# Table stores of a graph convolution moved from SyncE's stream into ScalarE's, two stores behind its copies

**Profile.** How to read it: one execution, slowest core, us unless ns; L and a number is a source line. 1 busy time by engine, 2 the same in 40 slices (tenths; PEclk the granted TensorE clock), 3 DMA queues, 4 the chain that set the end, 5 groups by cost and what they waited for, 6 DMA issues and landing times.

```text
span 1975.2 us, 29491 instructions
## 1 busy us (share of the span) xinstructions
PE 1600.7 (81%) x6571; PEld 813.1 (41%) x6571; DVE 1041.9 (53%) x3400; ACT 996.7 (50%) x2898; POOL 1481.7 (75%) x1567
## 2 busy tenths in 40 slices
PE   4798999899989847787888988988999988745445
PEld 4343444343333235555544553543434434322223
DVE  5532354454444147777756763764856747224332
ACT  3787555455555487777755763654735635000001
POOL 7777777777777777777777777777777777777774
PEclk9999999999999955555566557558666587756556
DMA  9799999999999612222121221211211111122112
GB/s 175 289 395 398 398 402 395 399 395 395 396 398 396 244 45 49 49 55 49 49 50 37 55 48 33 48 44 32 50 43 39 48 33 38 32 64 50 26 27 80
DMA packets 148577, 308.68 MB, mean 156 GB/s; under 512 B 52012, under 2 KB 52295, under 8 KB 148078
## 3 DMA queue, kind: packets, MB, share of 16 engines
q1 hardware_dynamic: 84242, 233.16, 30.8%
q0 software_dynamic: 49568, 50.86, 11.3%
q10 hardware_dynamic: 14588, 22.76, 4.1%
HBM read 80.28 MB, written 226.35 MB: 155 GB/s over the span
## 4 chain that ended last, share of the span: by engine, by line
POOL 40%; issue 13%; PE 1%; ACT 1%; DVE 0%; DMA 0%; DVEq 0%; ACTq 0%
POOL shared L642 40%; ACT res L788 0%; PE zps L1240 0%; ACT res L775 0%; DMA shared<-z_table,idx_all 0%; PE aps L1455 0%; PE aps L1433 0%; ACT acc L816 0%; DVE acc L1127 0%; PE mps L1472 0%; PE aps L1472 0%; PE aps L1240 0%; PE aps L1415 0%; DVE zst L1137 0%; PE zps L1369 0%
## 5 line engine op out<-in xcount | busy, mean ns | idle before, releaser
L642 POOL DMA_INDIRECT shared<-z_table,idx_all x1021 | 970.4, 950 | 311.5 <-issue 308.5
L614 POOL DMA_INDIRECT acc<-in_x,idx_all x520 | 498.3, 958 | 158.6 <-issue 158.6
L788 ACT ACTIVATE res<-res,hw 128x64 f32<-128x64 f32 x1056 | 357.0, 426 | 181.0 <-DVE hw L1191 178.7
L1144 DVE TENSOR_SCALAR shared<-iota,rel_all,wgt_all 128x36 f32<-128x36 f32 (+9 forms) x1035 | 306.6, 327 | 207.7 <-PE aps L1415 86.3
L1283 PE MATMUL zps<-wp,res 128*128 128x512 bf16 x1395 | 328.2, 381 | 15.5 <-DVE zst L1019 7.0
L1415 PE MATMUL zps<-shared 128*64 128x52 f32 (+9 forms) x1026 | 194.2, 315 | 89.3 <-DMA shared<-z_table,idx_all 80.1
L1415 PE MATMUL aps<-shared 128*64 128x36 f32 (+9 forms) x1016 | 189.5, 315 | 91.6 <-DMA shared<-z_table,idx_all 81.6
L679 ACT ACTIVATE zst<-zps 128x512 f32<-128x512 f32 (+1 forms) x332 | 190.5, 597 | 135.8 <-DMA z_table<-zst 118.9
L1433 PE MATMUL mps<-wp,res 128*128 128x160 f32 (+4 forms) x432 | 208.5, 589 | 51.8 <-ACT res L788 51.8
L1415 PEld LDWEIGHTS zps<-shared 128*64 128x64 f32 x1026 | 123.1, 190 | 274.7 <-DMA shared<-z_table,idx_all 173.7
L1415 PEld LDWEIGHTS aps<-shared 128*64 128x64 f32 x1016 | 120.0, 191 | 276.1 <-DMA shared<-z_table,idx_all 150.4
(11 more groups left out here) (225 smaller groups left out, 1497.0 us busy)
## 6 DMA issues: line engine op xcount, KB each, us to landing
z_table<-zst SPq DMA_DIRECT2D x388, 512.0 KB, 6.8
wp<-z_table SPq DMA_DIRECT2D x1536, 0.2 KB
head_rows<-acc SPq DMA_DIRECT2D x66, 256.0 KB, 6.5
res<-head_rows ACTq DMA_DIRECT2D x64, 256.0 KB
shared<-z_table,idx_all POOLq DMA_INDIRECT x1021, 2.4
acc<-in_x,idx_all POOLq DMA_INDIRECT x520, 5.5
wp<-z_table ACTq DMA_DIRECT2D x256, 0.2 KB
zst<-in_x ACTq DMA_DIRECT2D x12, 256.0 KB
```

Of the source, the lines that this page charges most:

```text
L614: e.indirect_dma_start(out=ring[:, b % NRING, i, :], out_offset=None, in_=x, in_offset=bass.IndirectOffsetOnAxis(ap=idx_first[:, t:t + 1] ...
L642: e.indirect_dma_start(out=ys[:, q % NY, :], out_offset=None, in_=table[:, :], in_offset=bass.IndirectOffsetOnAxis(ap=idx_all[:, col:col + ...
L788: last = e.activation(ab[:, t % NABS, a, :], hs[:, n % 2, i, :], ACT.Relu, scale=hw[:, n % 2, 0, i, a:a + 1], bias=hw[:, n % 2, 1, i, a:a ...
L1144: made = e.tensor_scalar(oh[:, t % NOH, 0:w], iota[:, 0:w], rel_all[:, col:col + 1], wgt_all[:, col:col + 1], ALU.is_equal, ALU.mult)
```

**Old kernel.**

| | before |
|---|---|
| time, median of 3 runs | 1976.49 us (1976.08 to 1978.11) |
| the profiled execution | 1977.22 us, span 1975.2 us |
| PE / DVE / ACT / POOL busy, share of the span | 81% / 53% / 50% / 75% |
| POOL, head gathers (L614) x520 | 498.3 us busy, 958 ns each, idle before them 158.6 us |
| POOL, table gathers (L642) x1021 | 970.4 us busy, 950 ns each, idle before them 311.5 us |
| DMA traffic from 96 to 600 us | 397 GB/s, DMA share 1.02 |
| last table gather starts | 1952.68 us |
| ACT's own DMA issues in the second stage (L794) x64 | 326 ns median, 326 to 352 ns |

**Reference program.**

```python
h = maximum(layernorm(x), 0)
W = einsum('rb,bio->rio', comp, basis)              # 64 relations, 64 x 64 each
msg = h[src] * norm
s = segment_sum(msg, etype * N + dst, R * N).reshape(R, N, -1)
g = relu(einsum('rni,rio->no', s, W) + bias)
res = relu(h @ res_w.T + res_b)
y = g + res
out = x + (y - mean(y)) * rsqrt(var(y) + 1e-5) * gamma + beta
```

**Patch.** ScalarE's stream now issues the 392 table stores: before it copies into the buffer of store n it issues store n - 2, with the same wait on the copies of both banks, and the last two follow its last copies. SyncE keeps the store of the weights (`wd`) and the 66 batches, each waiting only on its own gathers. The formula `head_due` goes. Buffers, waits on landed stores and everything after the first stage stay.

```diff
+STORE_LATE = 2
@@
-        def head_due(n):
-            return max(0, min(NHB, int((62 + 3.05 * n / 2 - 34) / (1.28 * HB))))
@@ sync
-            stored = 0
-            for n, (t, h) in enumerate(STORES):
-                if n == 0:
-                    e.wait_ge(s_wcopy, 2 * F // CLS)
-                    e.dma_start(wd[:, :], wcopy.rearrange("p r f -> p (r f)")).then_inc(s_wd, 16)
-                while stored < head_due(n):
-                    store_head(stored)
-                    stored += 1
-                store_filled(e, n)
-                rows = LAST if t == NT - 1 else P
-                e.dma_start(zview[t * P:t * P + rows, h * ZT * BANK:(h + 1) * ZT * BANK],
-                            zst[0:rows, n % NZS, :, :].rearrange("p k n -> p (k n)")).then_inc(s_zst[n % NZS], 16)
-            for b in range(stored, NHB):
+            e.wait_ge(s_wcopy, 2 * F // CLS)
+            e.dma_start(wd[:, :], wcopy.rearrange("p r f -> p (r f)")).then_inc(s_wd, 16)
+            for b in range(NHB):
                 store_head(b)
@@ scalar
+            def store(n):
+                t, h = STORES[n]
+                rows = LAST if t == NT - 1 else P
+                store_filled(e, n)
+                e.dma_start(zview[t * P:t * P + rows, h * ZT * BANK:(h + 1) * ZT * BANK],
+                            zst[0:rows, n % NZS, :, :].rearrange("p k n -> p (k n)")).then_inc(s_zst[n % NZS], 16)
+
             def products(tiles):
 
                 for n in range(tiles[0] * NST, (tiles[-1] + 1) * NST):
                     t, h = STORES[n]
                     rows = LAST if t == NT - 1 else P
+                    if n >= STORE_LATE:
+                        store(n - STORE_LATE)
                     if n == NZS - HALF * F // (ZT * BANK):
                         e.wait_ge(s_wd, 16)
                     if n >= NZS:
@@
             products(tiles_of(NCH - 1))
+            for n in range(len(STORES) - STORE_LATE, len(STORES)):
+                store(n)
```

**Predicted.** GpSimd's unbroken gathers bound the end; 2.6 us of lag plus about 4 us of dry DMA land the table 6 to 7 us later against 5 us of slack, adding 1 to 2 us: 1978.0 us, range 1975.5 to 1989.

**Outcome.** About level: a run takes 0.36% more time than it did.

The kernel after takes 1984.51 us (median, 1980.70 to 1985.97, nine runs) against 1977.32 us (1976.02 to 1978.11, nine runs): a ratio of 1.0036, 95% interval 1.0025 to 1.0046, so it is slower by about 7 us. The profiled execution took 1982.75 us, its span is 1980.7 us, 5.5 us more than that of before.

The account below looks back on a forecast made before the run.

Parts of the forecast that it names:

- the likeliest case: Whole kernel: 1978.0 us, with a chance of 0.57 for a time within 0.2% of the kernel before.
- What bounds the end, and the slack: First table gather: GpSimd gathers without pause; the last table store lands near 667 us, some 5 us before it is wanted.
- The start, 2.6 us for the two stores of lag: Start of the table stores: two stores of lag start the DMA about 2.6 us later, not won back.
- About 4 us of dry DMA up to tile 24, none after it: First stage: issues just fill ScalarE up to tile 24, so DMA runs dry about 4 us; later they fit.
- Waiting for room replaces waiting for landings: ScalarE's table issues: median 1.23 us, mostly waiting for queue room, replacing the 202.9 us it waited for landed stores.
- The other side, 1990 us: First stage: ScalarE in a full queue returns PSUM banks late; TensorE loses 18 us, less 5 of slack; no own chance.

**Why the prediction was right and wrong.**

The time lay in the forecast range (1975.5 to 1989 us), but the likeliest case, 1978.0 us and no change beyond 0.2%, was not what came: the kernel became 0.36% slower, a case that had been given a chance of 0.40.

**The main cause.** The end of this kernel is GpSimd's unbroken row of gathers, and its first table gather waits for all 392 table stores and starts 0.97 us after the last landing. The last store landed at 667.7 us, which left 3.4 us of slack; with the change it lands at 679.1 us, 11.4 us later, and the first table gather starts 11.4 - 3.4 = 8.0 us later. Nothing more was lost behind it. The median time rose by 7.2 us, and the two profiled spans differ by 5.5 us, because the gathers behind the wait took 2.8 us less in that execution; such steps took 1277.9 to 1280.7 us in the six profiled executions. The table lands later because two costs came with the change, either of which is nearly enough alone (the head's batches are the gathered rows of x, 256 KB each, that are stored beside the table):

| last table store landed, time | SyncE issues the table | ScalarE issues the table |
|---|---|---|
| head's batches in the same queue | 667.7 us, 1972.7 us | 676.5 us, 1978.3 us |
| head's batches in the other queue | 676.8 us, 1979.6 us | 678.9 us, 1982.6 us |

(Each landing is of one trace, and that of 667.7 us was seen on the first chip. The times are of one chip, that of the experiments. Where both queues are used ScalarE issues one kind and SyncE the other; the head's places are the old ones in all four.)

The first cost is the second hardware queue. Moving only the 60 head batches into ScalarE's queue and leaving the table in SyncE's made the landing of a table store take 10.7 instead of 6.8 us, spread its 16 landing events over 5.3 instead of 2.0 us, and cost 6.9 us of time. The second comes with ScalarE's own stream: with everything in one queue again, but issued by ScalarE, the spread was 1.6 us and the time still 5.5 us longer. The copies hardly waited for landed stores there (1.5 us, where the kernel before has 202.9 us on ScalarE and 88.0 us on VectorE); almost all of ScalarE's idle time ended with an issue, of 1.1 us in the median. Holding each store back by one buffer, on SyncE, cost 0.6 us, within the uncertainty, so it is not the lag. Which part of the stream it is, the time in the issues, the wait for VectorE's copy before an issue or the 60 head issues, was not separated.

The two costs do not add: the last landing moved by 9.1 and 8.8 us alone and by 11.2 us with both, in single traces. (In time, 6.9 + 5.5 against 9.9 us for both does not show it, as the interval of the 9.9 us is 5.7 to 12.4.) It fits that with both costs ScalarE waits longer for landings and then finds more room in the queue (issues of 0.87 us in the change as made, 1.10 us in one queue), but this is an argument and no run tests it.

**What bounds the end, and the slack.** Right: nothing was there to gain, and the only way to lose was a table that lands after GpSimd wants it. The forecast had a landing near 667 us and 5 us of slack; measured were 667.7 us and, since the gather starts 0.97 us after the landing, 3.4 us. That alone is 1.6 us of the miss.

**The start, 2.6 us for the two stores of lag.** It was said not to be won back. The first store went out 2.0 us later (68.1 against 66.1 us), but store 24 landed only 1.1 us later. One buffer of lag alone, on SyncE, moved the landings by 2.1 us at store 96 and 3.2 us at store 300, but the last one by 0.9 us and the time by 0.6 us, within the uncertainty. So at the end, where it counts, the term was too high.

**About 4 us of dry DMA up to tile 24, none after it.** This is the step that failed. The prediction compared ScalarE's busy time plus 0.33 us an issue with the length of the stretch, found it just full up to tile 24 and with room after it (201 + 84 of 388 us), and took the DMA rate as unchanged there. Up to tile 24 the size was about right by luck: store 96 landed 4.2 us later, but from 96 to 212 us the DMA engines did not run dry, they moved 397 GB/s as before. What came later there was the slowest part of a store: the first landing event of store 96 came 1.0 us sooner than before, the last 4.2 us later. With only the head's batches moved to the second queue, and no table store on ScalarE, store 96 was already 3.5 us late. After tile 24 the loss went on, to 8.4 us at store 300 and 11.4 at the end, where the prediction had none. The price of an issue was wrong too: the 384 table issues from 66 to 655 us took 305 us, not 127, and 95 us of that did not run beside an activation. Neither a busy sum nor the DMA share could show the loss: the share stayed at 1.02 while the rate fell from 397 to 393 GB/s. 1% of 388 us is 3.9 us, more than the whole slack. The Trainium skill (DMA: Bandwidth & Descriptors, Issuing engines are not separate DMA queues) says that DMAs of all issuing engines end on the same 16 DMA engines and that issuing from several saves only the time of the issue. The runs agree that nothing is gained in rate, and show a cost besides: with the head's batches alone moved to the second queue the rate from 212 to 600 us was 394 instead of 397 GB/s, and the kernel took 6.9 us more. The same page (Queues, rings and completion order) says that each DMA engine goes round its queues packet by packet; that fits parts of a store falling behind when another queue has traffic, but no view here shows the turns, so why about half of the 16 parts lag, and not all, stays open.

**Waiting for room replaces waiting for landings.** Right in part: ScalarE's waits for landed stores fell from 202.9 to 124.8 us, and the issues on its queue took 0.87 us in the median, over their shortest 0.34 us.

**The other side, 1990 us.** It had ScalarE, held at a full queue, return PSUM banks late to TensorE, which would lose 3% of 590 us and land the table 18 us late. ScalarE does stand in its issues, and its stream alone made the table 8.8 us late. But the way through TensorE is small: up to 720 us TensorE's waits for ScalarE's copies are 16.3 us in the change and 20.8 us with one queue, against 10.4 us up to 700 us before.

**The head's batches.** The prediction did not price them, neither their order nor their queue. The order shows no effect: with the batches held at their old places the table still landed at 678.9 us. The queue is one of the two costs, and as large as the other (6.9 and 5.5 us, with overlapping intervals; landings 9.1 and 8.8 us later).

**What to carry to other kernels.**

These are drawn from this one case, and no run tries them on another kernel. When a stream of stores saturates the DMA engines and something waits for its last landing, ask not only for bytes and busy time but for the landing of the slowest part: give the saturating stream one queue, keep the small stores in the same queue behind and between its own, and let an engine that has nothing else to do issue them. Before moving an issue to a compute engine, take its price from the median issue in the saturated stretch (1.23 us before, 0.87 us in the change as made) and not from the shortest (0.33 us), and count what does not fit beside the engine's other work. And where an engine waits for nothing, work out the slack of what it would wait for, down to the start of the waiter and not to the landing: 3.4 us of it was what made a landing 11.4 us late delay the first gather by 8.0 us.

**What the runs showed of the hardware.**

- Sixty batches of 256 KB in a second hardware queue, 16 MB beside 205 MB, took the landing of the other queue's stores from 6.8 to 10.7 us. The median store's events came in two groups: the first seven within 0.5 us, the last eight 3.8 to 5.3 us after the first, and one between. With one queue, whichever engine issued, the last came 1.6 to 3.0 us after the first.
- With all stores in one queue an issue takes 1.1 to 1.3 us in the median, whatever its size (the head's 256 KB too: 1.27 us before, 1.16 us from ScalarE). With the head's batches in another queue the table's issues took 1.12 us from SyncE and 0.76 to 0.87 us from ScalarE, and a head issue, from the queue that does not hold the table, 0.32 to 0.33 us.
- A gather that waits for stores starts 0.97 us after the last of their landing events (in all four kernels where it waited).
- A DMA issue on ScalarE's queue runs beside an activation (copy at 300.95 us for 0.60 us, issue at 301.03 us for 1.08 us), so only the part that outlasts the activation is lost: with one queue 177 us of the 448 us that 443 issues took from 66 to 655 us, 0.4 us each.
